# Moving the bf16 parts of the softmax maxima and the residual sum from VectorE to GpSimd

### What is the reference?

```python
mod = jax.nn.silu(c) @ Wa + ba
sh_msa, sc_msa, g_msa, sh_mlp, sc_mlp, g_mlp = jnp.split(mod, 6, axis=1)
x = x + g_msa[:, None, :] * _attn(_modulate(_ln(x), sh_msa, sc_msa), Wq, Wk, Wv, Wp, bp)
x = x + g_mlp[:, None, :] * _mlp(_modulate(_ln(x), sh_mlp, sc_mlp), W1, b1, W2, b2)
# _attn: causal softmax(q k^T / 3) v, then @ Wp + bp;  _mlp: silu(x @ W1 + b1) @ W2 + b2
```

### What was edited?

The high part and the low part of the maxima are computed on GpSimd, after the selects of the same half; the sum of x and the gated attention too, at the end of its step. VectorE takes the second-norm statistics of b-3 instead of b-2, and the moments and the inverse deviation of the first 28 sequences follow one step later. Waits that keep buffers safe go with them.

```diff
--- before.py
+++ after.py
@@ -409,6 +409,24 @@
                 g.affine_select(out=part, in_=part, compare_op=ALU.is_ge, fill=0.0, base=0,
                                 pattern=[[0, HH // 2], [1, 128]], channel_multiplier=-1).then_inc(s["p_ready"], 1)
 
+            def maxima_parts(i, u, h):
+
+                b, p = 4 * i + u, u % 2
+                pool.wait_ge(s["max_done"], 4 * b + 2 * h + 2)
+                if due(2 * b + h - 1):
+                    pool.wait_ge(s["mT_done"], 2 * b + h - 1)
+                m = mx[:, h, :].rearrange("p (n c) -> p n c", n=2)
+                standing()
+                g.tensor_copy(mm_part(h, 0), m).then_inc(s["mhi"], 1)
+                pool.wait_ge(s["mhi"], 2 * b + h + 1)
+                g.tensor_tensor(mm_part(h, 1), m, mm_part(h, 0), ALU.subtract).then_inc(s["mm_ready"], 1)
+
+            def add_attention(i, u):
+                b, p = 4 * i + u, u % 2
+                pool.wait_ge(s["gated_read"], b + 1)
+                row = xr[:, bass.ds(b, 1), :]
+                g.tensor_tensor(row, row, gated[:, :].unsqueeze(1), ALU.add).then_inc(s["x1_ready"], 1)
+
             def split_w1():
 
                 pool.wait_ge(s["w1_in"], 2 * 16)
@@ -444,6 +462,8 @@
                 if behind >= 1:
                     select(*later(i, u, -1), 0, 0)
                     select(*later(i, u, -1), 0, 1)
+                if more >= 0:
+                    maxima_parts(i, u, 0)
                 if more >= 4:
                     modulate1(*later(i, u, 4))
                 if more == 0:
@@ -451,8 +471,12 @@
                 if behind >= 1:
                     select(*later(i, u, -1), 1, 0)
                     select(*later(i, u, -1), 1, 1)
+                if more >= 0:
+                    maxima_parts(i, u, 1)
                 if more >= 4:
                     split1(*later(i, u, 4))
+                if behind >= 2:
+                    add_attention(*later(i, u, -2))
                 if more == 0:
                     modulate2(0, 1)
                 if more < 0:
@@ -465,6 +489,7 @@
                 split_y(b, t, "ym2_ready", "yhi2_ready", "y2_ready", "xT2_done", b - 1)
 
             sequences(pool, step)
+            add_attention(*LAST)
             with pool.Fori(2, NPAIR) as j:
                 modulate2(j, 0)
                 modulate2(j, 1)
@@ -565,7 +590,7 @@
             deviation(2, XG, NB)
 
             def step(i, u, behind, more):
-                if more == 1:
+                if more == 0:
                     deviation(3, 0, NEARLY)
                 if behind >= 2:
                     evacuate_ctx(*later(i, u, -2))
@@ -694,27 +719,13 @@
             def maxima(i, u, h):
 
                 b, p = 4 * i + u, u % 2
+                if due(2 * b + h - 1):
+                    dve.wait_ge(s["mm_ready"], 2 * b + h - 1)
                 for n, k in enumerate(S_BANK):
                     dve.wait_ge(s["s_done"], 4 * b + 2 * h + n + 1)
                     v.tensor_reduce(mx[:, h, n * HH // 2:(n + 1) * HH // 2],
                                     bank[k][:, :].rearrange("p (h t) -> p h t", t=128), AX.X, ALU.max)\
                         .then_inc(s["max_done"], 1)
-
-            def maxima_high(i, u, h):
-
-                b, p = 4 * i + u, u % 2
-                dve.wait_ge(s["max_done"], 4 * b + 2 * h + 2)
-                if due(2 * b + h - 1):
-                    dve.wait_ge(s["mT_done"], 2 * b + h - 1)
-                v.tensor_copy(mm_part(h, 0), mx[:, h, :].rearrange("p (n c) -> p n c", n=2))\
-                    .then_inc(s["mhi"], 1)
-
-            def maxima_low(i, u, h):
-
-                b, p = 4 * i + u, u % 2
-                dve.wait_ge(s["mhi"], 2 * b + h + 1)
-                v.tensor_tensor(mm_part(h, 1), mx[:, h, :].rearrange("p (n c) -> p n c", n=2),
-                                mm_part(h, 0), ALU.subtract).then_inc(s["mm_ready"], 1)
 
             def evacuate_T(i, u, w):
                 b, p = 4 * i + u, u % 2
@@ -746,14 +757,10 @@
                 b, p = 4 * i + u, u % 2
                 dve.wait_ge(s["wp_done"], b + 1)
                 dve.wait_ge(s[f"bcg_in{p}"], 16 * (2 * i + u // 2) + 16)
+                if due(b):
+                    dve.wait_ge(s["x1_ready"], b)
                 v.tensor_tensor(gated[:, :], bank[B_CTX][:, 0:D], bcg[p][:, :], ALU.mult)\
                     .then_inc(s["gated_read"], 1)
-
-            def add_attention(i, u):
-                b, p = 4 * i + u, u % 2
-                dve.wait_ge(s["gated_read"], b + 1)
-                row = xr[:, bass.ds(b, 1), :]
-                v.tensor_tensor(row, row, gated[:, :].unsqueeze(1), ALU.add).then_inc(s["x1_ready"], 1)
 
             def statistics(i, u):
                 b, p = 4 * i + u, u % 2
@@ -807,32 +814,27 @@
                     residuals(*later(i, u, 1))
                 if more >= 0:
                     maxima(i, u, 0)
-                    maxima_high(i, u, 0)
                 if behind >= 2:
                     invert_sums(*later(i, u, -2))
-                if more >= 0:
-                    maxima_low(i, u, 0)
                 if behind >= 2:
                     divide(*later(i, u, -2))
                 if more >= 1:
                     evacuate_T(*later(i, u, 1), 0)
                 if more >= 0:
                     maxima(i, u, 1)
-                    maxima_high(i, u, 1)
-                    maxima_low(i, u, 1)
                 if more < 0:
                     evacuate_y2(0, 0)
                 if more >= 1:
                     evacuate_T(*later(i, u, 1), 1)
                 if behind >= 2:
                     gate_attention(*later(i, u, -2))
-                    add_attention(*later(i, u, -2))
-                    statistics(*later(i, u, -2))
-                if more == 2:
+                if behind >= 2 and not (isinstance(i, int) and i == 0 and u == 2):
+                    statistics(*later(i, u, -3))
+                if more == 1:
 
                     dve.wait_ge(s["stats2"], NEARLY)
                     moments(3, st2, 0, NEARLY)
-                if more == 1:
+                if more == 0:
                     inverse_deviation(3, 0, NEARLY)
                     dve.wait_ge(s["scaled"], NB)
                     normalize2(0)
@@ -843,8 +845,8 @@
             invert_sums(*LAST)
             divide(*LAST)
             gate_attention(*LAST)
+            statistics(NB // 4 - 1, 2)
             normalize2(2)
-            add_attention(*LAST)
             statistics(*LAST)
             dve.wait_ge(s["stats2"], NB)
             moments(4, st2, NEARLY, NB)
```

### Where does the old version spend its time?

One profiled execution on the slowest core, in us unless ns is written; L12 is line 12 of the kernel. 1 busy time (PEld: TensorE's weight loads), 2 busy tenths in 40 slices (PEclk: granted clock), 3 DMA queues, 4 the chain that ended last, 5 costly groups with the idle time before them and its releaser, 6 DMA issues. The chain is left out here.

```text
span 399.2 us, 13080 instructions
## 1 busy us (share of the span) xinstructions
PE 336.4 (84%) x4042; PEld 258.4 (65%) x4042; DVE 286.9 (72%) x738; ACT 215.9 (54%) x511; POOL 269.5 (68%) x633
## 2 busy tenths in 40 slices
PE   4256888888889799888888888988777999999996
PEld 0043456656666566656666556665556999999996
DVE  3566778887888878888888888888953645454542
ACT  3112756665667566665657656665645544433442
POOL 3265787776777777776777767764476677777760
PEclk9998899999999999999999999999988999999999
DMA  6650111111121013121121112101220555545542
GB/s 178 173 136 1 25 26 40 33 26 26 33 34 24 23 26 39 26 23 24 29 36 26 23 23 36 32 10 12 44 42 17 106 110 107 100 104 105 108 89 46
DMA packets 30745, 21.19 MB, mean 53 GB/s; under 512 B 4479, under 2 KB 30401, under 8 KB 30722
## 3 DMA queue, kind: packets, MB, share of 16 engines
q1 hardware_dynamic: 30722, 20.91, 27.1%
HBM read 18.16 MB, written 2.47 MB: 52 GB/s over the span
## 5 line engine op out<-in xcount | busy, mean ns | idle before, releaser
L699 DVE TENSOR_REDUCE mx<-bank 128x4 f32<-128x512 f32 x128 | 82.0, 681 | 24.0 <-PE bank L969 23.8
L540 ACT ACTIVATE P<-bank 128x512 f32<-128x512 f32 x128 | 73.5, 601 | 40.6 <-PE bank L996 40.6
L409 POOL TENSOR_SCALAR_AFFINE_SELECT P<-P 128x512 f32<-128x512 f32 x128 | 78.5, 635 | 10.7 <-ACT P L540 9.1
L603 ACT ACTIVATE hT<-bank,b1c 128x256 f32<-128x256 f32 (+1 forms) x80 | 36.7, 474 | 49.2 <-PE bank L1119 49.0
L364 POOL TENSOR_TENSOR ts<-tn,bcm 128x144 f32<-128x144 f32 x64 | 31.9, 499 | 43.8 <-DMA bcm<-modulation 40.4
L1012 PE MATMUL bank<-P,vx 128*10 128x128 f32 x1024 | 35.2, 277 | 21.0 <-DVE gated L749 19.6
L943 PE MATMUL bank<-identb,stack 128*128 128x128 bf16 x512 | 41.1, 225 | 11.1 <-POOL stack L400 9.5
L397 POOL TENSOR_SCALAR stack<-resid 128x288 bf16<-128x288 f32 x32 | 14.6, 456 | 47.3 <-DVE resid L690 47.3
L724 DVE COPY qkT<-bank 128x1024 bf16<-128x1024 bf16 x64 | 43.4, 678 | 3.2 <-PE bank L943 3.2
L549 ACT COPY ctxT<-bank 128x512 f32<-128x512 f32 x32 | 18.7, 585 | 48.7 <-PE bank L1012 45.5
L943 PEld LDWEIGHTS bank<-identb,stack 128*128 128x128 bf16 x512 | 31.5, 101 | 18.4 <-POOL stack L400 17.0
(11 more groups left out here) (120 smaller groups left out, 837.0 us busy)
## 6 DMA issues: line engine op xcount, KB each, us to landing
bcm<-modulation SPq DMA_DIRECT2D x64, 144.0 KB, 3.4
bcg<-modulation SPq DMA_DIRECT2D x64, 72.0 KB, 3.1
xr<-in_x SPq DMA_DIRECT2D x4, 576.0 KB, 5.7
out<-xr SPq DMA_DIRECT2D x16, 144.0 KB, 2.7
qkT<-mT SPq DMA_DIRECT2D x128, 2.0 KB
w<-in_L_cond_W SPq DMA_DIRECT2D x2, 288.0 KB
wa_a<-in_L_cond_Wa SPq DMA_DIRECT2D x1, 432.0 KB
modulation<-mod SPq DMA_DIRECT2D x2, 54.0 KB, 2.4
```

Of the source, the lines that this page charges most:

```text
L409: g.affine_select(out=part, in_=part, compare_op=ALU.is_ge, fill=0.0, base=0, pattern=[[0, HH // 2], [1, 128]], channel_multiplier=-1).the ...
L540: a.activation(P[h][:, n * HH // 2:(n + 1) * HH // 2, :], bank[ST_BANK[n]][:, :].rearrange("p (h t) -> p h t", t=128), ACT.Exp, scale=SCAL ...
L603: a.activation(hT[q][0:n, c, :], bank[H_BANK[c]][0:n, 0:256], ACT.Silu, bias=b1c[0:n, c:c + 1]).then_inc(s["silu_done"], 1)
L699: v.tensor_reduce(mx[:, h, n * HH // 2:(n + 1) * HH // 2], bank[k][:, :].rearrange("p (h t) -> p h t", t=128), AX.X, ALU.max)\
```

### How fast was the old version?

| | before |
|---|---|
| time, median of 3 (lowest to highest) | 397.79 us (397.58 to 398.57) |
| profiled execution: time, span | 400.97 us, 399.2 us |
| TensorE busy | 336.4 us (84%) |
| VectorE busy | 286.9 us (72%) |
| ScalarE busy | 215.9 us (54%) |
| GpSimd busy | 269.5 us (68%) |
| DMA queue of all data, share of 16 engines | 27.1% |
| transpose of the maxima on TensorE (L984), median | 0.230 us |

### What did the forecast say?

The prediction took VectorE to set 8.17 us a sequence before, and a loop through GpSimd and the row transfer 8.6 us after. It summed 397.8 + 12.5 (about 28 sequences) + 1 (last sequence) = 411 us, range 400 to 421.

### Faster or slower?

New time over old: 1.0438, so slower.

The changed kernel took 415.66 us (median of 4 runs, 415.02 to 417.26) against 398.03 us (397.58 to 398.57, 4 runs) for the kernel before: a ratio of 1.0438, 95% interval 1.0409 to 1.0467, or 17.6 us more. Its profiled execution took 415.2 us with a span of 413.4 us.

The account below looks back on a forecast made before the run.

Parts of the forecast that it names:

- VectorE's row of operations at 8.17 us a step: Attention steps before the change: VectorE runs almost without a gap from first maxima reduction to gating product, setting 8.17 us.
- the sum lay in TensorE's shadow: Attention step before the change: VectorE's residual sum and statistics stand in the shadow of the stretch that sets the period.
- the move alone would shorten the step by over 1 us: Attention step: four small operations leaving VectorE's stretch, sum and statistics its shadow, would alone cut the period over 1 us.
- The loop, summed to 8.6 us a step: Attention steps: placements, row transfer, modulation, selects, GpSimd parts, transpose and copy close at 8.6 us; 0.45 more, about 28 sequences.
- The passage to the MLP stage, put at 1 us: Last attention sequence: statistics end one step later, GpSimd waits for normalization before selects and parts; 1 us net, an estimate.
- The strongest way to the other side: Attention steps: freed engines start the row transfer earlier, so the loop is no limit; about 394 us; chance of faster 0.12.
- 8.0 us a step for GpSimd's own work: Attention steps if the transfer lands in time: GpSimd's 6.4 us plus about 1.6 us set 8.0 us a sequence.

### Why was the prediction right, and where its terms were off?

**Main cause.** The changed kernel takes 415.66 us instead of 398.03 mainly because the move closed a loop between GpSimd and SyncE's in-order queue. The second pair of maxima parts came to stand behind the selects and the modulation of a later sequence; the modulation waits for shift and scale rows, and these are requested only behind the placements of the previous step's maxima. The loop takes 8.44 us a step, where the kernel before took 8.18. The run that shows it requested the rows one step earlier and changed nothing else: 389.88 us, 25.8 us less, at 7.52 us a step. The same edit in the kernel before gave 397.96 us against 398.4, no difference. A second cause, worth 4.9 of the 14.2 us between the two traces, is a wait of 6.5 us of TensorE at the passage to the MLP stage, told below. The Trainium skill, DMA: Bandwidth & Descriptors, section Anatomy of one DMA — SWDGE (gpsimd) path, says that any semaphore wait happens on the issuing sequencer before dispatch. The section is on transfers issued by GpSimd; here, in SyncE's queue, the trace agrees: the request is issued at 188.17 us, 0.21 us after the fourth placement's issue ends at 187.96, though the buffer that it fills was last read by the modulation that ended at 176.14 us.

**What bounds the kernel before: VectorE's row of operations at 8.17 us a step.** Right. With the four small operations and the sum gone, VectorE's maxima wait 63.9 us for scores between 60 and 280 us, up to 2.8 us at a time. With only the sum moved off it, the step is 8.12 us: the sum lay in TensorE's shadow, as the prediction had it. The prediction also said that the move alone would shorten the step by over 1 us; it cannot be had quite alone, as GpSimd then sets 7.52 us, 0.66 under 8.18.

**The loop, summed to 8.6 us a step.** The mechanism was right; the size was 0.16 too high. The prediction took 3.67 us from the request to the modulation's start, 2.25 for modulation and selects, 0.55 for the parts, 0.6 for transpose and copy, and 1.5 for the placements. One traced step of the changed kernel (179.87 to 188.17 us) has 3.54, 2.23, 0.49, 0.51 and 1.53, together 8.30; the mean of the 24 steps between GpSimd's 8th and 32nd modulation is 8.44. Those 24 steps cost 6.3 us more, and the three ahead of them, from the 5th modulation, 2.5 us. The prediction counted 28 steps with 12.5 us (its own terms, 8.6 - 8.17 in 28 steps, give 12.0), so this term was about 3.7 us too high: a gain or loss of a loop is the small difference of two sums, and an error of 0.2 us in 8.6 nearly halves it.

**The passage to the MLP stage, put at 1 us.** Mis-sized: from GpSimd's 32nd modulation, the last of the attention stage, to the sixth of the MLP stage it took 59.17 us against 54.29, so it cost 4.9 us. In the last sequence's step GpSimd's program has the first MLP modulation ahead of the second selects and the second parts. Since statistics and normalization now end a step later, GpSimd waits 3.51 us for VectorE's normalized rows:

```profile
302.33 0.49 POOL L364 TENSOR_TENSOR ts<-tn,bcm 128x144 f32<-128x144 f32 x1 [3.51 <-DVE tn L703]
```

and TensorE behind it for 6.51 us:

```profile
306.27 0.29 PE L986 MATMUL bank<-identb,mm 128*128 128x128 bf16 x1 [6.51 <-POOL mm L422]
```

In and behind that stretch the granted clock falls, from 1.00 (288 to 300 us) to 0.71 and to 0.50, which is from 2.4 to 1.2 GHz, and TensorE, after 6.5 us without work, goes on at half speed into the stretch from 312 us (window, PE, PEld, DVE, ACT and POOL busy, clock, DMA share, GB/s; the first row is for the start, below):

```profile
42.00:46.00 4.00, 3.63 (x31) 2.07 (x29) 2.10 (x4) 3.20 (x7) 3.61 (x11) 0.50 0.03 6
...
300.00:304.00 4.00, 0.00 (x0) 0.00 (x0) 2.24 (x10) 0.00 (x0) 1.43 (x5) 0.71 0.00 1
304.00:308.00 4.00, 1.73 (x33) 1.21 (x33) 0.00 (x0) 0.26 (x1) 3.67 (x11) 0.50 0.00 0
308.00:312.00 4.00, 3.29 (x26) 2.39 (x19) 0.95 (x3) 1.67 (x3) 1.40 (x5) 0.50 0.48 87
312.00:316.00 4.00, 3.51 (x24) 2.57 (x26) 1.23 (x5) 1.36 (x3) 2.11 (x5) 0.58 0.03 8
```

The kernel before has a lower clock in its passage too (0.58 from 292 to 296 us, 0.70 and 0.88 from 304 to 312), so only the difference counts, and what is the wait's and what the clock's was not separated. The prediction counted the wait net of what VectorE saves and had no term for the clock behind it. With the sum and statistics put back on VectorE, and the parts left on GpSimd, the passage took 54.31 us; with the sum and statistics moved alone it took 58.99. So all of the 4.9 us belongs to that half of the change.

**The start, in part not in the prediction.** GpSimd's 8th modulation comes 3.15 us later, 65.59 against 62.44 us. Of this, 0.66 us stand at the 5th (41.65 against 40.99), where the first sequence's parts wait on GpSimd behind the split of the first MLP weight (about 4.3 us, to 41.1 us) and stand ahead of the modulation: the prediction had no term for it. The other 2.5 us come in the three steps up to the 8th, which took 23.94 us against 21.45 and are among the 28 that the prediction counted. With the rows requested early they took 22.00, so 1.9 of the 2.5 go when the rows come earlier. TensorE's half clock lasts longer there: from 42 to 46 us the granted clock is 0.50 in the changed kernel (the first row of the fence above), and 0.50 also with the rows requested early, against 0.91 in the kernel before:

```profile
42.00:46.00 4.00, 3.62 (x29) 1.99 (x28) 2.35 (x4) 3.26 (x7) 3.36 (x11) 0.50 0.05 14
...
42.00:46.00 4.00, 2.98 (x31) 1.32 (x29) 3.22 (x7) 3.37 (x8) 3.63 (x10) 0.91 0.10 26
```

It comes with the parts: with the parts alone moved the 8th modulation stands at 65.18, with the sum and statistics alone at 62.32. What the slow clock itself costs was not separated; the kernel with the early request has the same clock there and needs 0.55 us more than the kernel before for the three steps.

**The strongest way to the other side: if the rows land in time, about 394 us.** That is what requesting the rows a step earlier made, and it gave 389.88 us. The prediction's 8.0 us a step for GpSimd's own work, 6.4 and 1.6, was too high (7.52): GpSimd had been busy 29.3 of 40 us, or 6.0 us a step of 8.18, and four parts of 0.19 to 0.20 us and a sum of 0.49 add 1.3.

**The sum.** Predicted 397.8 + 12.5 + 1 = 411, range 400 to 421; measured 415.66. The two traces lie 14.2 us apart: 0.7 up to the 5th modulation, 8.8 in the 27 steps to the 32nd, 4.9 at the passage, -0.2 in the rest. So the loop's term was 3.7 us too high and the passage's 3.9 too low, and the two errors nearly cancelled: that the total is nearer than its terms is luck. Most of what is left of the miss is that the two traces lie 3.4 us closer together than the medians.

### What carries over to other kernels?

Before work moves to an engine with idle time, write down what that engine's program waits for just ahead of the new place, and follow it back: if it leads to the result of the moved work, one step earlier, the whole turn is a bound on the step, whatever the busy shares say. Here GpSimd was 73% busy in the steps before the change, and the bound was one transfer's place in a queue; asking for the rows one step earlier, into a buffer already free, turned 4% slower into 2% faster. And look at the first and last steps by themselves: a block of work in the first step, or an early start of the next stage in the last one, that was harmless can stand ahead of the moved work.

### What did the runs show of the hardware?

In these kernels the four small operations took less time on GpSimd than on VectorE, where they ran beside GpSimd's selects. The changed kernel's GpSimd, 60 to 260 us (busy, mean ns of one):

```profile
L428 POOL TENSOR_TENSOR xr<-xr,gated 128x144 f32 (+1 forms) x24 | 11.7, 488 | 0.0
...
L422 POOL TENSOR_TENSOR mm<-mx,mm 128x8 bf16<-128x8 f32 x47 | 9.6, 203 | 4.0
L420 POOL CAST mm<-mx 128x8 bf16<-128x8 f32 x47 | 8.9, 189 | 0.0
```

On VectorE before, in the same stretch, the cast (L709) took 336 ns and the subtraction (L716) 492 ns in the mean; the sum, 128x144, took 313 ns there and takes 488 here. The Trainium skill, GPSIMD Engine Reference, section Engine selection, gives two-input elementwise work to VectorE, GpSimd being about 2x slower. For the 128x144 sum the trace agrees in direction (1.56 times slower); for the 128x8 subtraction the measurement goes the other way (203 ns against 492), but only beside the selects: with none running VectorE took 0.13 to 0.17 us for it, as the next rows show.

VectorE's small subtraction is slow when a select runs on GpSimd beside it. In the kernel with only the sum and statistics moved, VectorE's subtraction (L725) and GpSimd's select (L409), 180 to 190 us:

```profile
181.97 1.23 POOL L409 TENSOR_SCALAR_AFFINE_SELECT P<-P 128x512 f32<-128x512 f32 x2 [0.70 <-ACT P L549]
...
182.72 0.50 DVE L725 TENSOR_TENSOR mm<-mx,mm 128x8 bf16<-128x8 f32 x1
...
185.10 1.23 POOL L409 TENSOR_SCALAR_AFFINE_SELECT P<-P 128x512 f32<-128x512 f32 x2
...
185.79 0.55 DVE L725 TENSOR_TENSOR mm<-mx,mm 128x8 bf16<-128x8 f32 x1
```

and in its last steps, 286 to 298 us:

```profile
287.24 0.13 DVE L725 TENSOR_TENSOR mm<-mx,mm 128x8 bf16<-128x8 f32 x1
...
287.75 1.23 POOL L409 TENSOR_SCALAR_AFFINE_SELECT P<-P 128x512 f32<-128x512 f32 x2 [3.61 <-ACT P L549]
...
289.30 0.17 DVE L725 TENSOR_TENSOR mm<-mx,mm 128x8 bf16<-128x8 f32 x1
```

Under a select (181.97 to 183.20 and 185.10 to 186.33) it takes 0.50 and 0.55 us; with no select running (287.24 is before one, 289.30 after it) 0.13 and 0.17 us. The select is not alone in this: in the kernel before, at 290.06 us, the subtraction took 0.38 us beside GpSimd's modulation product (289.93 to 290.42). The cast ahead of it, which reads one input, is slower too: 0.28 and 0.50 us at 182.36 and 185.26, under the same two selects, against 0.17 us at 287.00 and 289.09. The Trainium skill, GPSIMD Engine Reference, section Specifications, states that GpSimd shares its SBUF interfaces with VectorE and that VectorE instructions in a 2-port perf mode or with two SBUF inputs contend; the rows of the subtraction fit that, but no run here took the selects away to show it, and whether the cast ran in such a mode no run here shows.
